# Merged attention program of a decoder: score rows turned an iteration later, a separate order and separate banks while no heads run, key halves in two row groups, an even split of the unpack

### Which function is being tuned?

```python
def _L1_attn_ref(x, Wq, bq, Wk, bk, Wv, bv, Wo, bo, key_weights):  # 32 heads of 64, 8 key heads
    ...
    q = apply_rope(q)
    k = apply_rope(k)
    qg = q.reshape(B, NUM_KV, GROUP, S, HEAD_DIM)
    scores = jnp.einsum('bkgsd,bktd->bkgst', qg, k) * SCALE
    scores = scores * key_weights.reshape(1, NUM_KV, GROUP, 1, 1)
    scores = jnp.where(causal, scores, -jnp.inf)
    a = jax.nn.softmax(scores, axis=-1)
    o = jnp.einsum('bkgst,bktd->bkgsd', a, v)
    ...
    return o @ Wo.T + bo

def _L1_xattn_ref(x, cond, Wq, bq, Wkv, bkv, Wp, bp):  # 16 heads of 16, all 1024 keys for every query
    ...
    q = _fq_sym(q, axis=-1)
    k = _fq_sym(k, axis=-1)
    v = _fq_sym(v, axis=2)
    attn = jnp.einsum('bhqd,bhkd->bhqk', q, k)
    attn = jax.nn.softmax(attn.astype(jnp.float32), axis=-1)
    attn = _fq_unsigned(attn, axis=-1)
    out = jnp.einsum('bhqk,bhkd->bhqd', attn, v)
    ...
    return out @ Wp + bp
```

### What does the change do?

Rows are turned, and scores taken, in the iteration after the rows' own; later parts of a step move with them. The iterations without heads get an order of their own on each engine, and in them the turned probabilities, the values and the projection use the heads' idle banks 0, 1 and 2. Each use of a bank gets a semaphore of its own. Keys are laid out so that the first 512 sit in rows 0 to 63 and the other 512 in rows 64 to 127; the query parts are turned into both halves (32 transposes in two turns for each tile, where there were 8 in one). ScalarE and VectorE each unpack two of four pairs for every head, where odd heads had one and three. Heads start at iteration 15. VectorE and GpSimd are reordered in the same manner as the engines shown.

```diff
-        KEYS_FIRST, KEYS_LATER = range(NB // 2), range(NB // 2, NB)
-
-        def turned_keys_pe(pe, tiles, bank=None):
+        def turned_keys_pe(pe, units, bank=None):
             pe.wait_ge(keys_step, K_STEPS * NCH)
             pe.wait_ge(signal("ident_b_ready"), 1)
-            for b in tiles:
-                claim_(pe, ("kspT", b), bank)
-                for j in range(PAIRS):
-                    ins = pe.transpose(at(("kspT", b)).bitcast(BF16)[:, j * P:j * P + P], kspT[:, b, j * P:j * P + P], ident_b[:])
-                ins.then_inc(full_of(("kspT", b)), 1)
+            for u in units:
+                for q in range(2):
+                    key = ("kspT", u, q)
+                    claim_(pe, key, bank if bank is None else bank + q)
+                    for h in range(PAIRS):
+                        for half in range(2):
+                            ins = pe.transpose(at(key).bitcast(BF16)[half * SPL:half * SPL + SPL, h * P:h * P + P],
+                                               k_parts[:, u + 4 * half, PAIRS * q + h, :], ident_b[:])
+                    ins.then_inc(full_of(key), 1)
...
-        C_STEPS, E_STEPS, E_BEHIND = NB * KV, NB * HX, 14
-        ITERATIONS = C_STEPS + E_BEHIND + 3
-        KEYS_AT = (4, 5, 6, 7)
-        rows_full, six_read, seven_read = sem("rows_full"), sem("six_read"), sem("seven_read")
+        C_STEPS, E_STEPS, E_BEHIND = NB * KV, NB * HX, 15
+        ITERATIONS = C_STEPS + E_BEHIND + 2
+        KEYS_AT = {1: 2, 2: 3}
...
-        ACT_PAIRS = (2, 1)
+        ACT_PAIRS = 2
...
+        def probs_bank(s):
+            return 0 if s < E_BEHIND - 3 else B_TURN
+
+        def values_bank(s):
+            return 1 if s < E_BEHIND - 3 else B_TURN
+
+        def y_bank(s):
+            return 2 if s < E_BEHIND - 4 else B_ROWS
+
+        def steps_in_order():
+
+            done = {}
+
+            def at_step(i, lag, todo):
+                while done.get(todo, 0) < min(i - lag + 1, C_STEPS):
+                    done[todo] = done.get(todo, 0) + 1
+                    todo(done[todo] - 1)
+
+            return at_step
...
+            def claim(bank, read_by, count):
+
+                if bank in readers:
+                    pe.wait_ge(*readers[bank])
                 else:
-                    pe.wait_ge(banks.free[B_TURN], banks.n[B_TURN])
-                turn_bank[0] += 1
+                    pe.wait_ge(banks.free[bank], banks.n[bank])
+                readers[bank] = read_by, count
 
...
-            def turn_parts(b):
+            def turn_parts(b, q):
                 pe.wait_ge(query_step, QUERY_STEPS * b + PARTS_STEP)
-                claim_turn()
-                for j in range(PAIRS):
-                    ins = pe.transpose(psum[:, B_TURN, :].bitcast(BF16)[:, j * P:j * P + P],
-                                       q_parts[:, 2 * j:2 * j + 2, :].rearrange("p h c -> p (h c)"), ident_b[:])
+                claim(B_TURN, parts_copied, 2 * b + q + 1)
+                for h in range(PAIRS):
+                    for half in range(2):
+                        ins = pe.transpose(psum[half * SPL:half * SPL + SPL, B_TURN, :].bitcast(BF16)[:, h * P:h * P + P],
+                                           q_parts[:, PAIRS * q + h, :], ident_b[:])
                 ins.then_inc(parts_turned, 1)
-                parts_copied[b] = turn_bank[0]
...
             def head_scores(g):
                 b, h = g // HX, g % HX
-                if h == 0:
-                    pe.wait_ge(seven_read, parts_copied[b])
-                if g >= 2:
-                    pe.wait_ge(copied_a, g - 1)
-                    pe.wait_ge(copied_v, g - 1)
-                else:
-                    for k in (2 * g, 2 * g + 1):
-                        pe.wait_ge(banks.free[k], banks.n[k])
-                r = slice(h % 2 * SPL, h % 2 * SPL + SPL)
+                pe.wait_ge(parts_copied, 2 * b + h // PAIRS + 1)
                 for n in range(G):
-                    ins = pe.matmul(scores_at(g)[:, n * 512:n * 512 + 512], qT_t[r, b % 2, h // 2, :],
-                                    kspT_j[r, h // 2, 4 * n:4 * n + 4, :], start=True, stop=True)
+                    claim(2 * (g % 2) + n, (copied_a, copied_v)[n], g + 1)
+                for n in range(G):
+                    r = slice(n * SPL, n * SPL + SPL)
+                    ins = pe.matmul(scores_at(g)[:, n * 512:n * 512 + 512], qT_t[r, b % 2, h, :],
+                                    key_halves[r, h // PAIRS, :, h % PAIRS, :], start=True, stop=True)
                 ins.then_inc(scores_full, 1)
...
-            for i in range(ITERATIONS):
-                at_tile(i, 7, turn_parts)
+            for i in range(E_BEHIND):
                 at_step(i, 0, rows)
+                at_step(i, 1, turn_rows)
+                if i in KEYS_AT:
+                    turned_keys_pe(pe, [KEYS_AT[i]], 2)
+                at_step(i, 3, turn_probs)
+                at_step(i, 4, project)
+                at_tile(i, 5, turn_x)
+                at_tile(i, 6, queries)
+                at_step(i, 1, scores)
+                at_step(i, 3, values)
+            at_step(E_BEHIND - 1, 2, turn_probs)
+            at_step(E_BEHIND - 1, 3, project)
+            for i in range(E_BEHIND, ITERATIONS):
+                at_tile(i, 8, lambda b: turn_parts(b, 0))
+                at_tile(i, 9, lambda b: turn_parts(b, 1))
+                at_step(i, 0, rows)
+                at_step(i, 3, values)
                 at_head(i, 0, 0, head_scores)
-                at_step(i, 2, values)
                 at_head(i, 1, 1, turn_counts)
                 at_head(i, 1, 0, weighted_values)
-                at_step(i, 2, project)
-                if i in KEYS_AT:
-                    turned_keys_pe(pe, [KEYS_LATER[KEYS_AT.index(i)]], KEYS_AT.index(i))
-                at_tile(i, 4, turn_x)
-                at_step(i, 0, turn_rows)
+                at_tile(i, 5, turn_x)
+                at_step(i, 1, turn_rows)
+                at_step(i, 3, project)
                 at_head(i, 0, 1, head_scores)
                 at_head(i, 1, 1, weighted_values)
-                at_tile(i, 4, queries)
-                at_step(i, 0, scores)
-                at_step(i, 1, turn_probs)
+                at_tile(i, 6, queries)
+                at_step(i, 1, scores)
+                at_step(i, 2, turn_probs)
                 at_head(i, 0, 0, turn_counts)
 
...
-            for i in range(ITERATIONS):
+                act.activation(rT_t[:, g % 2, 0:ACT_PAIRS], counts_of(g, 0), ACT.Copy).then_inc(copied_a, 1)
+
+            for i in range(E_BEHIND):
+                at_step(i, 1, copy_rows)
                 if i in KEYS_AT:
-                    turned_keys_act(act, [KEYS_LATER[KEYS_AT.index(i)]])
-                at_tile(i, 4, copy_x)
-                at_step(i, 0, copy_rows)
+                    turned_keys_act(act, [KEYS_AT[i]])
+                at_step(i, 3, copy_probs)
+                at_tile(i, 5, copy_x)
+                at_step(i, 3, copy_values)
+                at_step(i, 1, exp_all)
+            at_step(E_BEHIND - 1, 2, copy_probs)
+            at_tile(E_BEHIND - 1, 7, lambda b: copy_parts(b, 0))
+            for i in range(E_BEHIND, ITERATIONS):
+                at_step(i, 3, copy_values)
+                at_step(i, 2, exp_all)
+                at_head(i, 1, 1, unpack_first)
+                at_tile(i, 5, copy_x)
+                at_step(i, 1, copy_rows)
                 at_head(i, 0, 0, count_probs)
-                at_step(i, 1, copy_probs)
+                at_step(i, 2, copy_probs)
                 at_head(i, 0, 0, unpack_first)
-                at_tile(i, 6, copy_parts)
+                at_tile(i, 7, lambda b: copy_parts(b, 0))
+                at_tile(i, 8, lambda b: copy_parts(b, 1))
                 at_head(i, 0, 1, count_probs)
-                at_step(i, 0, lambda s: exps(s, (0,)))
-                at_step(i, 1, copy_values)
-                at_step(i, 0, lambda s: exps(s, (1, 2, 3)))
-                at_head(i, 0, 1, unpack_first)
 
         QUERY_STEPS = 11
...
```

More of the change, by code:

```diff
@@ L262, in build @@
         k_parts = kspT[:].rearrange("p b (h c) -> p b h c", h=HX)
-        kspT_j = kspT[:].rearrange("p b (j t) -> p j b t", j=PAIRS)
+        key_halves = kspT[:].rearrange("p (q u) (h t) -> p q u h t", q=2, h=PAIRS)
         v_int = sb("v_int", [P, NB, D], F16)
@@ L283, in build @@
         q_parts = as_bf16(early[:, 0:2 * HX * DX]).rearrange("p (h c) -> p h c", h=HX)
-        qT_t = as_bf16(early[:, 512:512 + N]).rearrange("p (r j t) -> p r j t", r=2, j=PAIRS)
-        q_rows = early[:, 512 + N:512 + N + D].rearrange("p (h c) -> p h c", h=HX)
-        oT1 = early[:, 768 + N:768 + N + 6 * P].rearrange("p (r n) -> p r n", r=3)
+        qT_t = as_bf16(early[:, 512:512 + 2 * N]).rearrange("p (r h t) -> p r h t", r=2, h=HX)
+        q_rows = early[:, 512 + 2 * N:512 + 2 * N + D].rearrange("p (h c) -> p h c", h=HX)
+        oT1 = early[:, 768 + 2 * N:768 + 2 * N + 6 * P].rearrange("p (r n) -> p r n", r=3)
```

(185 more changed lines are left out.)

27 lines of the change are left out of this document (10 added, 17 removed).

### Where does the old version spend its time?

How to read it: one execution, slowest core, us unless ns; L and a number is a source line. 1 busy time by engine, 2 the same in 40 slices (tenths; PEclk the granted TensorE clock), 3 DMA queues, 4 the chain that set the end, 5 groups by cost and what they waited for, 6 DMA issues and landing times. The chain is left out here.

```text
span 1047.4 us, 17173 instructions
## 1 busy us (share of the span) xinstructions
PE 902.6 (86%) x5462; PEld 563.5 (54%) x5463; DVE 647.2 (62%) x1774; ACT 518.5 (50%) x1279; POOL 329.9 (31%) x478
## 2 busy tenths in 40 slices
PE   7799899999677779989899998989986556999996
PEld 3686766666444445555555555555543224546565
DVE  1644547444523458888888889988886666522225
ACT  2213112222336437878777878878786554122220
POOL 2311100001735544446445555545541001020004
PEclk9889889999779989999999999999997556799998
DMA  9100000117000000000000000000006401011112
GB/s 355 39 1 2 1 0 21 40 40 293 1 0 1 1 1 2 1 2 1 2 2 1 2 1 2 2 1 2 2 1 281 201 1 61 1 55 40 50 41 90
DMA packets 14844, 42.91 MB, mean 41 GB/s; under 512 B 2608, under 2 KB 9776, under 8 KB 13616
## 3 DMA queue, kind: packets, MB, share of 16 engines
q1 hardware_dynamic: 13440, 38.22, 9.7%
q0 software_dynamic: 768, 2.10, 0.6%
q10 hardware_dynamic: 560, 1.64, 0.4%
HBM read 35.92 MB, written 6.03 MB: 40 GB/s over the span
## 5 line engine op out<-in xcount | busy, mean ns | idle before, releaser
L942 DVE TENSOR_REDUCE mx_t<-psum 128x1 f32<-128x1024 f32 x128 | 156.1, 1220 | 51.9 <-PE psum L687 51.9
L783 ACT ACTIVATE early<-psum,nb_t,sq_all 128x1024 uint8<-128x1024 f32 x128 | 154.1, 1204 | 10.9 <-POOL nb_t L1016 10.9
L993 POOL TENSOR_TENSOR region<-region,late 128x320 f32<-128x320 f32 x64 | 74.9, 1171 | 170.1 <-DVE region L824 170.1
L687 PE MATMUL psum<-kspT,early 64*128 64x512 bf16 x256 | 86.7, 422 | 41.6 <-DVE early L948 38.2
L948 DVE CAST early<-psum 128x512 f16<-128x512 uint8 (+1 forms) x128 | 104.3, 815 | 2.1 <-PE psum L695 1.8
L591 PE MATMUL psum<-region,XT 128*128 128x384 f32 x256 | 104.4, 533 | 0.0
L749 ACT ACTIVATE probs_zone<-probs_zone,region 128x128 f32<-128x128 f32 x256 | 100.1, 395 | 3.9 <-DVE region L856 3.9
L850 DVE CUSTOM_DVE_ANT_0 probs_zone<-psum,late 128x128 f32<-128x128 f32 x256 | 59.3, 286 | 37.1 <-PE psum L617 36.3
L1016 POOL TENSOR_SCALAR nb_t<-mx_t,nsq_all 128x1 f32<-128x1 f32 x128 | 34.2, 267 | 150.3 <-DVE mx_t L942 145.5
L1314 PE MATMUL psum<-early,region 128*128 128x256 f32 (+4 forms) x464 | 76.5, 356 | 5.0 <-DVE region L1725 3.4
L645 PE MATMUL psum<-region,early 128*128 128x256 f32 x256 | 73.3, 409 | 6.3 <-ACT early L762 6.3
(11 more groups left out here) (255 smaller groups left out, 1669.7 us busy)
## 6 DMA issues: line engine op xcount, KB each, us to landing
early<-in_fc SPq DMA_DIRECT2D x16, 256.0 KB, 2.9
region<-in_w_dn SPq DMA_DIRECT2D x1, 4096.0 KB, 32.5
region<-in_w_qkv SPq DMA_DIRECT2D x1, 3072.0 KB, 12.7
region<-in_WoT SPq DMA_DIRECT2D x1, 2048.0 KB, 20.3
early<-x_slots SPq DMA_DIRECT2D x16, 128.0 KB, 2.1
x_slots<-H SPq DMA_DIRECT2D x1, 1920.0 KB, 20.2
y_slots<-early SPq DMA_DIRECT2D x15, 128.0 KB, 1.7
region<-in_b_qkv SPq DMA_DIRECT2D x1, 1536.0 KB, 15.9
```

The source lines that it names most:

```text
L687: ins = pe.matmul(scores_at(g)[:, n * 512:n * 512 + 512], qT_t[r, b % 2, h // 2, :], kspT_j[r, h // 2, 4 * n:4 * n + 4, :], start=True, st ...
L783: act.activation(c_t[:, g % 2, :], scores_at(g), ACT.Exp, bias=nb_t[:, g % 2:g % 2 + 1], scale=sq_all[:, b, h:h + 1], accum_out=sums_t[:, ...
L942: dve.tensor_reduce(mx_t[:, g % 2:g % 2 + 1], scores_at(g), AX, ALU.max).then_inc(maxed, 1)
L993: pool.tensor_tensor(crossed[:, s % 2, :].rearrange("p (g a c) -> p g a c", g=GRP + 1, a=2), raw[:, 0:n].rearrange("p (g a c) -> p g a c", ...
```

### How long did it take before?

| | |
|---|---|
| median of 3 runs | 1040.4 us (1038.9 to 1042.84) |
| profiled execution | 1049.23 us, span 1047.4 us |
| PE, DVE, ACT, POOL busy, share of the span | 86%, 62%, 50%, 31% |
| 285 to 382 us (steps alone) of 97 us: PE, DVE, ACT busy | 71.1, 39.3, 45.3 us |
| 560 to 600 us (steps and heads) of 40 us: PE, DVE, ACT busy | 36.3, 34.4, 31.7 us |
| 840 to 850 us (heads alone) of 10 us: PE, DVE, ACT busy | 5.4, 6.3, 5.8 us |
| granted clock in these three stretches | 0.92, 1.00, 0.50 |

### What was predicted before the run?

The attention program was taken as bound by TensorE and the waits its order of work puts on it. Terms of -16, -22 and +3 us summed to -35 us, giving 1005 us, range 982 to 1027 us.

### Faster or slower?

Change in run time: -5.3%.

The changed kernel takes 986.75 us (median of 4 runs, 983.07 to 989.47) against 1041.62 us before (median of 4 runs), a ratio of 0.947 with a 95% interval of 0.942 to 0.952. The profiled execution took 984.91 us, with a span of 983.1 us.

What follows compares the result with a forecast made beforehand.

Steps and rivals of the forecast that it cites:

- Steps alone: Iterations before the second attention's heads start: fourteen steps of 6.83 us become fifteen of 5.3 us, 16 us saved.
- The waits: TensorE's three stands per step before heads start, for rotated rows, their copy and the weighted values' copy: 1.97 us, all removed.
- The pair of score matmuls: Iterations with heads: a head's two score matmuls overlap in different row groups, 0.2 us a pair, 0.4 us an iteration.
- The mixed iterations: Iterations with steps and heads: net 0.45 us saved in each of 49, 22 us in all.
- rows that are ready earlier: Iterations with heads running: rotated rows available sooner, 0.2 us more saved per iteration.
- The loss to the tiles: Iterations with heads: four times as many query-part transposes and a second copy per tile cost 0.15 us an iteration.
- The rival of the forecast: ScalarE's new order makes heads wait 0.91 us per iteration, 45 us over 49, leaving about 1050 us; slower given 0.07.
- Heads alone: Iterations with heads and no steps: one mixed iteration traded for one of these, taken as even; no other gain counted.
- one traded iteration: One iteration with steps and heads becomes one with only heads; taken as even.
- The keys: The doubled turns of the second attention's keys: some 3 us added.

### Why the prediction had the direction and missed its sizes

The forecast was 1005 us with a range of 982 to 1027 us; measured were 986.75 us, inside the range, 18 us below its middle and 5 us above its lower end. It put -16 us on the iterations without heads, -22 us on the mixed ones, nothing on the heads alone, and +3 us on the keys.

The main cause of the 54.9 us is in two halves. The steps' work, rows turned an iteration later, with banks and an order of their own while no heads run, is worth 30.5 us: the kernel with only the two head changes takes 1017.3 us, with everything 986.75 us, and the stretch of steps alone takes 103.2 us with the one and 74.4 us with the other. The heads' work, two score matmuls in different row groups and an even unpack, is worth 23.3 us: put alone into the kernel before, it brings 1040.63 to 1017.3 us. Taken out of the whole change one at a time, the row groups cost 16.5 us and the even unpack 4.1 us, the latter within the noise.

- **Steps alone, forecast 96 to 80 us: too small by half.** The waits were the right ones, but both sizes were off. The old stretch took 105.4 us, not 14 times the 6.83 us of a steady step: its first four iterations, with two waits of 3.11 us and a mean granted clock of 0.68 from 282 to 312 us, took 34.5 us instead of 27.3. The new step takes 4.48 us, not 5.3: the other engines kept up, and the removed waits cost more than the idle time shown. Idle was 1.97 us a step, but the step without it shrank by 2.35 us. This reads as neighbours overlapping where no wait lies between them, which was not tried by itself: from the turn of the rows to the next group it took 0.54 us beside the wait (1.12 less 0.58), and 0.32 us without one. Of the gain up to the first head maximum (109.3 to 76.9 us) the later turn with the mixed order gives 18.1 us and order and banks of their own 14.3 us, as the run without these two shows (91.2 us, 997.82 us in all). The order needs the banks for that: with turned probabilities and values put back into the shared bank a step took 5.73 us, hardly less than the 5.87 us with neither, and the kernel took 1001.78 us. The banks without the order were not tried.
- **The pair of score matmuls, forecast 0.2 us shorter: right for the pair, not for the iteration.** It went from 0.52 to 0.32 us. The Trainium skill, page TensorEngine Tiling (Array Packing), section Key Properties, says "Tiles operate independently"; the trace agrees, 0.32 us where one row group takes 0.52. But two pairs were to give the iteration 0.4 us. With both matmuls put back in one row group it grew by 0.20 us (6.62 to 6.82), and the two head changes alone, in the kernel before, took 0.12 us off it (7.29 to 7.17): waits take up the rest.
- **The mixed iterations, forecast 0.60 us gained and 0.15 lost: net 0.45, measured 0.36.** An undisturbed iteration gained 0.67 us (7.29 to 6.62), near the forecast 0.60, but the split was wrong and the two errors made up for each other by luck: 0.4 us was given to the pairs, which bring 0.12 to 0.20, and 0.2 us to rows that are ready earlier, where 0.4 to 0.55 us came with the later turn and the new order (which of the two was not tried). The loss to the tiles was mis-sized, 0.31 us (4.3 us in eight iterations before, 6.8 after). Of these 2.5 us, 1.8 lie in the two iterations that turn query parts, where each of two turns now brings ScalarE a copy of 1.02 us, and 0.6 where X and queries are made: X now waits behind ScalarE's four exponentials, and TensorE stood 1.69 us for it, 0.56 before. The rival of the forecast, ScalarE's order making heads wait in every iteration for 0.91 us, came true in part: the scores of each undisturbed iteration wait 0.46 us for ScalarE's unpack, where before TensorE stood 0.35 us for the rotated rows. Only the wait for X reaches 0.91 us and more, once per tile.
- **Heads alone, left out of the sum.** The forecast counted one traded iteration as even and gave the stretch no gain: this term was put at nothing without a reason. Two heads went from 6.29 to 5.23 us: 0.79 us by the row groups (6.02 us with one group) and 0.27 us by the even unpack (5.50 us without it). The two add up to the whole 1.06 us. The stretch shrank from 97.0 to 94.1 us although it holds one iteration of 5.2 us more. Fifteen iterations of 5.23 us for 14 of 6.29 us would have made it 9.6 us shorter; the stretch begins with the last steps, whose parts now reach one iteration further, and where the other 6.7 us lie was not followed.
- **The keys, forecast +3 us.** No run has the keys alone. The iteration with the second of the two late turns took 5.43 us and the next one 4.77 us, against 4.48 us: 1.2 us more, in which ScalarE also has other work. The first of these turns lies in an iteration of 4.0 us, before the steps fill it.

### What carries over to other kernels?

Sum every stage that a shorter instruction appears in, the one in which the engine looks idle above all: where each engine waits for the next, a chain sets the time, and each 0.4 us off a link is 0.4 us off the head. A shared buffer can cost a wait per use: here 1.18 us per step. Idle buffers and an order that uses them together gave 14.3 us; the order without the buffers gave 0.14 us a step. When a piece of work is moved behind others on a busy engine, look for the rare consumers of that engine, here the copy of X, as well as for the frequent ones.

### What was not expected?

The slow start is only in part explained. Where two waits of 3.11 us stand at the start of the merged part, the granted clock averaged 0.68 from 282 to 312 us in the kernel before and 0.77 in the one with the head changes alone (3.10 us there). Without them it was 1.00 in the whole change and with the order of the mixed iterations used from the start. That the waits hold the clock down does not follow. In the kernel before, the clock was at 0.50 from 274 us on, ahead of the first rows. And without such waits it averaged only 0.86 with turned probabilities and values put back into the shared bank, and 0.91 with the uneven unpack of odd heads put back; in both it fell after a wait of 1.89 us for copied rows, and the whole change has the same wait without a fall. What decides it stays open. The Trainium skill, page TensorE: Matmul & The Clock Gate, Part 1, gives the two levels as 1.2 and 2.4 GHz; the 0.50 of the heads alone is the lower one. In that stretch the overlap of a head's two matmuls was worth 0.39 us a head, twice the 0.20 us by which it shortens the pair at the full clock.
